# A graph network on one core: the last step's last chunk as two chunks, its update as one operation, its last stores on two queues

## The diff under test

The last step alone gets eight chunks: the first six as before, then two of two tiles in place of the one of four (chunk numbers 7 and 8 in the code, 256 and 192 columns wide). Their projections have new places in `HOOKS`. In the last step `update` is replaced: a new operation `last_base` computes (1 - decay * dt) * h + x1 into the output tile before the tanh is there, and after the tanh one operation, `last_update`, adds dt * diff and signals `t_fin`. Chunk 8's three pieces are stored by two engines: SyncE issues those of 93 and 63 rows, ScalarE the one of 34; chunk 7's five (55, 72, 25, 97 and 4 rows) stay with SyncE.

```diff
+ENDS = (2, 2)
...
-    K0 = [sum(TILES[:c]) for c in range(NCH)]
+    SIZES = TILES + ENDS
+    K0 = [sum(TILES[:c]) for c in range(NCH)] + [KT - sum(ENDS), KT - ENDS[1]]
...
+        def chunks_of(t):
+            return list(range(NCH)) if t < LAST else list(range(NCH - 1)) + [NCH, NCH + 1]
...
+        LAST_STORES = (PIECES[NCH + 1][0::2], PIECES[NCH + 1][1::2])
...
-                for c in range(NCH):
-                    sp.wait_ge(t_fin, c + 1)
-                    for piece in PIECES[c]:
+                for i, c in enumerate(chunks_of(LAST)):
+                    sp.wait_ge(t_fin, i + 1)
+                    for piece in PIECES[c] if c <= NCH else LAST_STORES[0]:
...
-                         6: ((5, project_up, 5), (16, project_down, 5))}
+                         6: ((5, project_up, 5), (16, project_down, 5)),
+                         NCH: ((9, project_up, 5), (24, project_down, 5)),
+                         NCH + 1: ((5, project_up, NCH), (20, project_down, NCH))}
...
+                act.wait_ge(t_fin, NCH + 1)
+                for piece in LAST_STORES[1]:
+                    act.dma_start(piece_rows(out, piece), ...).then_inc(t_store, 16)
...
+                def last_base(c):
+                    v = tiles_of(x1_all, c)
+                    dve.wait_ge(t_x1, 16)
+                    nc.vector.scalar_tensor_tensor(v, tiles_of(state, c), decay[:, 2:3], v, ALU.mult, ALU.add)\
+                        .then_inc(t_base, 1)
+
+                def last_update(c):
+                    n = turn(LAST, c)
+                    v = tiles_of(x1_all, c)
+                    dve.wait_ge(t_tanh, n + 1)
+                    dve.wait_ge(t_base, n - LAST * NCH + 1)
+                    nc.vector.scalar_tensor_tensor(v, diff[:, 0:nodes(c)], DT, v, ALU.mult, ALU.add).then_inc(t_fin, 1)
...
-                    if t == LAST:
-                        dve.wait_ge(t_x1, 16)
-                        nc.vector.tensor_tensor(tiles_of(x1_all, c), tiles_of(x1_all, c), s, ALU.add).then_inc(t_fin, 1)
-                        return
...
+                for before, c in zip(last[1:], last[2:]):
+                    if c <= NCH:
+                        mean(t, c)
+                        before_tanh(t, before)
+                    else:
+                        before_tanh(t, before)
+                        mean(t, c)
+                    last_update(before)
+                    split_hidden(t, c)
+                    last_base(c)
+                before_tanh(t, last[-1])
+                last_update(last[-1])
```

More of the change, by code:

```diff
@@ L68, in pieces @@
     def pieces(c):
-        for tile in range(K0[c], K0[c] + TILES[c]):
+        for tile in range(K0[c], K0[c] + SIZES[c]):
             for j in range(CLASSES):
@@ L76, in pieces @@
                     yield j + CLASSES * (lo - first), hi - lo, lo - tile * P, tile
-    PIECES = [list(pieces(c)) for c in range(NCH)]
+    PIECES = [list(pieces(c)) for c in range(NCH + len(ENDS))]
     def piece_rows(dram, piece):
@@ L234, in graph_layers_kernel @@
         s_soh, s_moh, s_mused, s_bankfree = sem("s_soh"), sem("s_moh"), sem("s_mused"), sem("s_bankfree")
-        N_XLOADS = sum(len(p) for p in PIECES)
+        N_XLOADS = sum(len(p) for p in PIECES[:NCH])
         N_WLOADS = 9
@@ L877, in product @@
                     wait(pe, u_x1, c)
-                    for i in range(TILES[c]):
+                    for i in range(SIZES[c]):
                         last = nc.tensor.matmul(Y[:, i * D:(i + 1) * D], agg[:, i * P:(i + 1) * P], w0t,
@@ L921, in project_down @@
                     pe.wait_ge(t_hlo, 2 * n + 2)
-                    for a in range(TILES[c]):
+                    for a in range(SIZES[c]):
                         for half in range(2):
@@ L983, in _, with after @@
                         aggregate(NCH + n0 + c, t, c, tiles=LATE).then_inc(t_agg, 1)
-                    for c in range(2, NCH):
-                        n = n0 + c
-                        def after(k, n0=n0, c=c):
+                    for c in chunks_of(t)[2:]:
+                        n = turn(t, c)
+                        def after(k, t=t, c=c):
                             for tile, part_of, chunk in HOOKS[c]:
                                 if k == tile:
-                                    part_of(n0 + chunk, chunk)
+                                    part_of(turn(t, chunk), chunk)
                         pe.wait_ge(t_aggs, n - 1)
                         aggregate(NCH + n, t, c, None, after).then_inc(t_agg, 1)
-                project_up(STEPS * NCH - 1, NCH - 1)
-                project_down(STEPS * NCH - 1, NCH - 1)
+                project_up(turn(LAST, NCH + 1), NCH + 1)
+                project_down(turn(LAST, NCH + 1), NCH + 1)
             @block.scalar
@@ L1059, in _ @@
                         gelu(t, c)
-                    tanh(t, NCH - 2)
-                    gelu(t, NCH - 1)
-                    tanh(t, NCH - 1)
+                    for before, c in zip(chunks_of(t)[NCH - 2:], chunks_of(t)[NCH - 1:]):
+                        tanh(t, before)
+                        gelu(t, c)
+                    tanh(t, chunks_of(t)[-1])
+                act.wait_ge(t_fin, NCH + 1)
+                for piece in LAST_STORES[1]:
+                    act.dma_start(piece_rows(out, piece), piece_tile(x1_all.rearrange("p (k d) -> p k d", k=KT), piece))\
+                        .then_inc(t_store, 16)
             @block.vector
@@ L1125, in mean @@
                 def mean(t, c):
-                    n = t * NCH + c
+                    n = turn(t, c)
                     w = width(c)
@@ L1176, in _ @@
                 dve.wait_ge(u_x1out, 16 * NCH)
-                for t in range(STEPS):
+                for t in range(LAST):
                     mean(t, 0)
@@ L1194, in _ @@
                     update(t, NCH - 1)
+                t, last = LAST, chunks_of(LAST)
+                mean(t, 0)
+                mean(t, 1)
+                split_hidden(t, 0)
+                split_hidden(t, 1)
+                last_base(0)
+                before_tanh(t, 0)
+                last_base(1)
+                last_update(0)
+                for before, c in zip(last[1:], last[2:]):
[10 more added lines that the diff above has]
+                last_update(last[-1])
 _INS = ['x', 'src', 'dst', 'L0_gnn_W', 'L0_gnn_b', 'L1_gnn_W_in', 'L1_gnn_b_in', 'L1_gnn_W1', 'L1_gnn_b1', 'L1_gnn_W2',
```

54 lines of the change are left out of this document (28 added, 26 removed).

## The computation

```python
h = maximum(layernorm(x), 0)
x = x + segment_sum(h[src], dst) @ W.T + b           # layer 0
h = tanh(maximum(layernorm(x), 0) @ W_in + b_in)     # layer 1
for step in range(12):                               # dt = 0.5
    agg  = segment_sum(h[src], dst) / deg
    diff = tanh(gelu(agg @ W1 + b1) @ W2 + b2)       # 128 -> 256 -> 128
    h    = h + (diff - decay * h) * dt
x = x + h
```

## Where the time went without the edit

| what | us |
| --- | --- |
| median of 3 runs (1415.83 to 1416.16) | 1415.96 |
| the profiled execution, its own time | 1417.02 |
| its span in the trace | 1415.3 |
| TensorE busy | 1268.6 |
| VectorE busy | 905.6 |
| ScalarE busy | 325.2 |
| mean granted TensorE clock, share of full | 0.965 |

### Its profile

The page is one execution under the profiler, slowest core; times in us unless marked ns, Lnnn a source line. Parts: engine busy times, 40 slices in busy tenths (PEclk is TensorE's granted clock), DMA queues, the critical chain, the costliest instruction groups (busy, mean ns, idle before and its releaser), DMA issues.

```text
span 1415.3 us, 21715 instructions
## 1 busy us (share of the span) xinstructions
PE 1268.6 (90%) x9386; PEld 738.7 (52%) x9386; DVE 905.6 (64%) x1300; ACT 325.2 (23%) x697; POOL 7.0 (0%) x16
## 2 busy tenths in 40 slices
PE   3656647789999999999999999999999999999995
PEld 2523535556655555555555555555555555555553
DVE  7999999954445566564646556566564656555464
ACT  0500328845521111111111111111111111111111
POOL 1000000000000000000000000000000000000000
PEclk9668979999999999999999999999999999999997
DMA  4000000011100000000000000000000000000100
GB/s 120 8 0 0 1 2 1 2 55 53 35 1 1 1 1 1 1 1 1 1 1 1 0 1 1 1 1 1 0 1 1 1 1 1 1 1 1 47 22 25
DMA packets 11917, 13.95 MB, mean 10 GB/s; under 512 B 1997, under 2 KB 10414, under 8 KB 11438
## 3 DMA queue, kind: packets, MB, share of 16 engines
q1 hardware_dynamic: 10484, 11.98, 2.7%
q10 hardware_dynamic: 1338, 0.59, 0.1%
HBM read 7.67 MB, written 4.89 MB: 9 GB/s over the span
## 4 chain that ended last, share of the span: by engine, by line
PE 59%; DVE 15%; issue 2%; ACT 2%; DVEq 0%
PE psum L867 46%; PE psum L925 7%; PE psum L915 5%; DVE work L1149 3%; DVE work L1146 2%; DVE work L1161 2%; DVE state L1163 2%; DVE work L1154 2%; ACT work L1051 1%; DVE parts L1170 1%; DVE agg L1130 1%; DVE work L1136 1%; DVE work L1134 1%; PE psum L879 0%; PE psum L894 0%
## 5 line engine op out<-in xcount | busy, mean ns | idle before, releaser
L867 PE MATMUL psum<-adj,parts 128*128 128x512 f16 (+2 forms) x4550 | 891.6, 352 | 3.3 <-PEq L692 1.8
L867 PEld LDWEIGHTS psum<-adj,parts 128*128 128x128 f16 x4550 | 441.6, 98 | 398.2 <-DVE parts L1107 2.2
L1130 DVE TENSOR_TENSOR agg<-psum,rdeg 128x512 f32<-128x512 f32 (+2 forms) x84 | 52.3, 623 | 217.7 <-PE psum L867 216.4
L1051 ACT ACTIVATE work<-work 128x512 f32<-128x512 f32 (+1 forms) x84 | 49.0, 584 | 597.6 <-DVE work L1154 597.6
L1046 ACT ACTIVATE work<-psum,b_col,gelu_scale 128x512 f32<-128x512 f32 (+2 forms) x168 | 112.1, 716 | 248.1 <-PE psum L915 248.0
L925 PE MATMUL psum<-w_half,work 128*128 128x128 f16 x1800 | 115.3, 220 | 16.2 <-DVE work L1149 15.4
L925 PEld LDWEIGHTS psum<-w_half,work 128*128 128x128 f16 x1800 | 106.3, 98 | 40.6 <-issue 29.3
L1149 DVE SCALAR_TENSOR_TENSOR work<-work,mlp_scale 128x512 f16<-128x512 f32 (+2 forms) x168 | 115.0, 685 | 6.0
L1146 DVE TENSOR_SCALAR work<-work,mlp_scale 128x512 f16<-128x512 f32 (+2 forms) x168 | 75.2, 448 | 58.9 <-PE psum L925 38.9
L915 PE MATMUL psum<-work,w_half 128*128 128x512 f16 (+2 forms) x504 | 109.3, 353 | 2.1 <-DVE work L1136 1.8
L1161 DVE SCALAR_TENSOR_TENSOR work<-state,decay,work 128x512 f32<-128x512 f32 (+1 forms) x84 | 58.4, 695 | 54.7 <-ACT work L1051 54.7
(11 more groups left out here) (157 smaller groups left out, 701.1 us busy)
## 6 DMA issues: line engine op xcount, KB each, us to landing
x_scratch<-parts SPq DMA_DIRECT2D x1, 1600.0 KB, 6.3
parts<-x_scratch SPq DMA_DIRECT2D x1, 1600.0 KB, 6.6
rdeg<-rdeg_scratch SPq DMA_DIRECT2D x1, 1568.0 KB, 7.7
work<-x_scratch SPq DMA_DIRECT2D x4, 256.0 KB, 2.6
x_scratch<-work SPq DMA_DIRECT2D x4, 256.0 KB, 2.0
work<-x_scratch SPq DMA_DIRECT2D x3, 192.0 KB, 2.5
x_scratch<-work SPq DMA_DIRECT2D x3, 192.0 KB, 1.8
work<-in_L_gnn_W SPq DMA_DIRECT2D x2, 128.0 KB, 2.5
```

What stands on the lines that cost most here:

```text
L867: last = nc.tensor.matmul(bank_of(n)[:, 0:width(c)], parts[:, at:at + D], adj[:, k * NP + cols(c).start:k * NP + cols(c).stop], start=(k = ...
```

## Timing with the edit

The kernel now needs 0.54% less time.

| | before, us | after, us |
| --- | --- | --- |
| median of 5 runs each | 1415.96 | 1408.58 |
| lowest, highest | 1415.53, 1416.95 | 1407.94, 1408.83 |
| the profiled execution, its own time | 1417.02 | 1408.59 |
| its span | 1415.3 | 1406.7 |

The ratio of after to before is 0.9946 with a 95% interval of 0.9933 to 0.996: 7.4 us less. 7.9 less was predicted.

The account below looks back on a forecast made before the run. The prediction took TensorE to bound the steps as a whole, and a bare chain over three engines plus the store tail to bound the end. Its terms, 5.88 - 1.44 + 3.46 = 7.9 us less, gave 1408.1 us, range 1406.8 to 1410.2.

Parts of the forecast that it names:

- The narrower matmuls: TensorE after chunk 5's aggregation: 0.109 us per 256-column matmul, 0.0825 per 192-column one, 12.90 us until the last aggregation ends.
- T5: The end of chunk 5's aggregation in the last step, at 1385.27 us in the profile before the change.
- T8: The end of chunk 8's aggregation, the last in the changed kernel, predicted at 1398.17 us.
- Rivals 3 and 4: Matmuls: never shorter than a 98 ns weight load, 1408.9 us (chance 0.05); or paying every load unhidden, 1417.9 us (0.02).
- The cover: Before chunk 7's project_down: VectorE and ScalarE work hidden behind TensorE with 0.1 us to spare; nothing charged, up to 0.5 in range.
- The bare chain: From the last aggregation's end to the last chunk's first store, one chunk over three engines: 12.24 us before, 6.36 predicted.
- the midpoint: Chunk 8's project_down: 1.04 us, the middle between 0.70 at full clock and 1.38 at half clock.
- The store tail: Last chunk's first store to span end: one DMA engine's packet stream, 6.32 us before, 2.86 predicted with the 97 rows hidden.
- priced at nothing: Last stores: issuing from ScalarE as well as SyncE was given no gain, the common DMA engine being busy either way.
- The sum: Whole end of the program: 5.88 - 1.44 + 3.46 = 7.9 us less, 1408.1 us for the median.
- Rival 1: Store tail: a fixed landing time of 3.27 us after SyncE's last issue, tail 4.03 us, time 1409.3 us; chance 0.13.
- Rival 2: Last stores: ScalarE's store issues as slowly as its slowest, 3.56 us, tail 5.1 us, time 1410.4 us; chance 0.05.

## Looking back

### Why the prediction was right

*The narrower matmuls.* 109 and 83 ns against 109 and 82.5 predicted; T5 to T8 12.89 us against 12.90. Rivals 3 and 4 (a floor at the weight load, or loads in series) fall with these numbers: 83 ns is below the 98 of a load.

*The cover.* It was called thin (0.1 us) and charged nothing. TensorE waited for nothing. The timeline after, around chunk 7's `project_down`:

```profile
1395.24 0.48 DVE L1167 SCALAR_TENSOR_TENSOR work<-work,mlp_scale 128x256 f16<-128x256 f32 x1
...
1395.92 0.74 PEld L936 LDWEIGHTS psum<-w_half,work 128*128 128x128 f16 x12
1396.00 0.83 PE L936 MATMUL psum<-w_half,work 128*128 128x128 f16 x12
```

The last operation of `split_hidden` ended at 1395.72, 0.2 us before the first weights were loaded. The kernel with three operations shows how little it takes to lose it.

*The bare chain.* Predicted 6.36 us from T8 to the first store, measured 6.09 (1397.51 to 1403.60). The terms ahead of `project_down` are each within 0.01. `project_down` was put at 1.04, midway between the two clocks, and took 0.86: the clock fell at 1402.4, behind it, as the windows after show (granted clock third from the end):

```profile
1401.00:1402.00 1.00, 0.68 (x12) 0.69 (x12) 0.57 (x2) 0.00 (x0) 0.00 (x0) 1.00 0.08 23
1402.00:1403.00 1.00, 0.14 (x3) 0.00 (x0) 0.48 (x1) 0.30 (x1) 0.00 (x0) 0.72 0.07 22
```

So the midpoint was 0.18 too long, and the 0.70 that I had for the full clock was 0.16 too short. The rows show what it lacks: `project_up`, which also begins on a standing TensorE, took 0.76 us for three matmuls before and 0.44 after, where three at the pace of the stream make 0.57 and 0.25. A burst that begins on a standing TensorE, and that the next engine waits for, costs 0.16 to 0.19 us more here than the same matmuls in a stream. For `project_up` this was in the measured time that I started from; for the 0.70 I left it out. The one update was put at 0.52 and took 0.45. In the second profile of the changed kernel the clock fell within `project_down`:

```profile
1400.65:1401.69 1.04, 1.00 (x12) 0.73 (x12) 0.25 (x2) 0.00 (x0) 0.00 (x0) 0.75 0.14 39
```

There it took 1.04 us and the chain 6.2, so this term does hang on the clock from run to run. The prediction took the midpoint because `project_down` would begin 3.8 us behind the last aggregation, where the clock fell in the kernel before. That distance is not fixed: it fell 4.9 and 4.3 us behind it in the two profiles of the changed kernel, and 6.1 in the version with the 97 rows in two, which computes as before.

*The store tail.* The mechanism held: the 97 rows were hidden, done at T8 + 5.7 against 5.9 predicted, and holding chunk 7's stores back costs 2.9 us. The size was off: 2.86 predicted from the first store on, 3.15 measured. The step that was mis-sized is the second queue, "priced at nothing": in this kernel it costs 0.2. The last packet comes 0.07 us later than with one queue, and the end 0.87 after the last packet in place of 0.74. The 0.07 goes with ScalarE's late packets; for the 0.14 no run shows a cause. ScalarE's store was not the last to land, which the prediction gave as a sign of being wrong: its packets end 0.17 us before SyncE's last.

*The sum.* T5 to the end was 30.02 us before, predicted 22.12, measured 22.13; the two errors, 0.27 too much in the chain and 0.29 too little in the tail, cancelled, and that is luck. The spans differ by 8.6, since T5 itself lies elsewhere in every execution, with the same TensorE stream ahead of it: between 1383.76 and 1385.27 in the twelve profiles. That the medians differ by 7.4 and not 7.9 probably has the same cause; the runs without a profile do not show their T5.

*Rival 1* (fixed landing) is refuted by the 97 rows in two, and by the tail itself: it wanted 4.03 us. *Rival 2* (a slow issue on ScalarE) did not happen in that form: the issue took 0.26 us, and only the packets were late.

What each part gives, from T5 to the end: 30.0 before; 27.9 with the short update alone (0.6 of it the clock); 25.7 with the split and the early stores, without the short update, 0.6 of it a low clock at the end; 25.0 with the split and the short update, without the early stores; 22.1 with all.

### What to carry to other kernels

At the end of a program the last piece of work runs bare over all engines, so a change there is worth what it takes off that piece's chain, not what it takes off the busiest engine. Make the last piece smaller, but only as far as the aggregation of the last still covers the projections of the one before, and shorten what stands ahead of the engine that feeds TensorE. Count the rows of a store by how many DMA engines share them: 97 rows, which no number from 2 to 16 divides, went to one engine, and everything behind them there waited. Issue such a store early, or cut it.

### What the runs showed of the hardware that I had not expected

- ScalarE's store, issued 0.01 us after SyncE's first, had its first packet 0.48 us after that one's in three profiles of three with SyncE's 93 rows first (the third is the version with three operations); 0.13 us after with 80 rows first, and 0.08 before with 55.
- With two queues the end of the span came 0.87 to 0.88 us after the last packet, with one queue 0.73 (with the 93 rows cut, 0.82 and 0.75). The second queue as such is not the cause: in the held-back version, with two queues too, it was 0.72; there ScalarE's store had landed 4 us earlier.
- A burst of matmuls that began on a standing TensorE and that the next engine waited for took 0.16 to 0.19 us more than the same matmuls in a stream (`project_up` and `project_down` of the last chunk).
- The short update alone gave 2.1 us (0.6 of it the clock), the split and the early stores alone 4.3, and all together 7.9. Beside the split the short update was worth 3.5: 1.8 of cover, 1.0 of operations, 0.6 of clock and 0.1 in `split_hidden`'s start.
